# Second attention: one transposed unit per step, bank 7 at every second unit, and the plain copy in front of the high part

## The chip, the cores and the metric

One core of a Trainium2 chip. The metric is the device time of one execution in microseconds, median of several runs.

## The reference

Two pre-norm layers on 2 x 1024 tokens of width 256, each an attention and a mixture of experts. The change is in the second attention: 16 query heads of 128 + 64 (rotated) channels, keys and values from a latent of width 64, causal softmax.

```python
qkv = hidden_states @ Wqkv
q, c_kv = jnp.split(qkv, [NH * D_QK], axis=-1)
k = (c_kv @ Wk_up).reshape(b, s, NKV, D_QK)
v = (c_kv @ Wv_up).reshape(b, s, NKV, D_V)
q = jnp.concatenate([q_nope, _rope(q_rope, s)], axis=-1)
k = jnp.concatenate([k_nope, _rope(k_rope, s)], axis=-1)
scores = jnp.einsum('bqhd,bkhd->bhqk', q, k) * scale
scores = jnp.where(causal[None, None], scores, jnp.finfo(scores.dtype).min)
probs = jax.nn.softmax(scores, axis=-1)
out = jnp.einsum('bhqk,bkhd->bqhd', probs, v).reshape(b, s, NH * D_V)
return out @ Wo
```

## The kernel before

The second attention runs 8 rounds (one batch row and one group of four heads each) of two head pairs `p`, and a pair has 16 units `s`: 128 queries of one head, against 128 to 1024 keys. In a unit TensorE makes the scores in banks 0 to 3, VectorE their negated row maximum, ScalarE the exponentials; some units later TensorE turns the 128 x 128 tiles of probabilities into banks 4 and 5, ScalarE empties bank 4 and VectorE bank 5, and TensorE multiplies them with the latent values into bank 6. Bank 7 (`psX`) serves one use at a time: 512-token chunks of the next queries and keys (`Qa0`, `K0`, ...), absorbed weights (`A`, `V`) and output rows (`O0` to `O3`). A chunk is copied plain by ScalarE, rotated by VectorE and GpSimd, summed by GpSimd, and split by ScalarE (high part) and GpSimd (low part). Each engine goes through the same steps in its own fixed order, taken from the tables `TURN_AT`, `VALUES_AT`, `SUMS_AT`, `NORMED_AT` and `X1_AT`; a step of 16 or more falls into the next pair.

Of the kernel before, what the change touches and what calls it, by code (L numbers as in the profile page):

```python
# [131 lines left out]

TURN_AT = {}
for _u in range(16):
    TURN_AT.setdefault(_u + (3 if _u < 8 else 2), []).append(_u)

VALUES_AT = {8: (0, 0, 2), 12: (1, 0, 4), 16: (2, 0, 6), 19: (3, 0, 4), 21: (3, 4, 8)}
VALUES_END = {8: 0, 12: 1, 16: 2, 21: 3}

SUMS_AT = {5: 0, 9: 1, 13: 2, 17: 3}  # L140
NORMED_AT = {11: 0, 14: 1, 18: 2, 23: 3}

X1_AT = [{0: "O1", 2: "Qa0", 3: "Qb0", 5: "O2", 7: "Qa1", 8: "Qb1", 10: "O3", 13: "V"},
         {0: "A", 1: "K0", 3: "Qa0", 4: "Qb0", 6: "K1", 8: "Qa1", 9: "Qb1", 14: "O0"}]
CHUNKS = [["Qa0", "Qb0", "Qa1", "Qb1"], ["K0", "Qa0", "Qb0", "K1", "Qa1", "Qb1"]]
CHUNKS_STEP, CHUNKS_FRONT = 10, 6
NTILE = 48
# [21 lines left out]
def build(nc, **A):  # L169
    ctx = ExitStack()  # L170
    with ctx:
        def sb(name, shape, dt=F32):
            return ctx.enter_context(nc.sbuf_tensor(name, shape, dt))
# [17 lines left out]
        before = sb("before", [P, P])  # L191
# [29 lines left out]
        V = ph("V", [P, NT, D])  # L221
# [120 lines left out]
        def uses(p, kind):  # L342

            def has(use):
# [6 lines left out]
                return kind != 7 or p == 0 or use == "O0"  # L351
            return {s: use for s, use in X1_AT[p].items() if has(use)}

# [3 lines left out]
        def chunk_index(n, p, use):  # L357
            return CHUNKS_FRONT + CHUNKS_STEP * n + (4 * p + CHUNKS[p].index(use))
# [161 lines left out]
        def _(pool):  # L520
# [46 lines left out]
            def attention1():  # L567
                pool.wait_ge(moe[0]["added"], 2 * NT)
                nc.gpsimd.memset(r2[:], 0.0).then_inc(a1["made"], 1)

                def where(p, use, par):
                    lo = int(use[-1]) * QC
                    if use[0] == "K":
                        return KH[:, par, lo:lo + QC], KL[:, par, lo:lo + QC]
                    h = "ab".index(use[1])
                    return QH[:, p, h, lo:lo + QC], QL[:, p, h, lo:lo + QC]

                def summed(c, at, use):
                    cols = slice(int(use[-1]) * QC, int(use[-1]) * QC + QC)
                    pool.wait_ge(a1["plain"], c + 1)  # L580
                    if not (isinstance(c, int) and c < 2):
                        pool.wait_ge(a1["split"], c - 1)
                    nc.gpsimd.tensor_tensor(F[:, at % 2, :], r1[:, at % 2, :], rope[:, 0, cols], ALU.mult).then_inc(a1["cosined"], 1)  # L583
                    pool.wait_ge(a1["roped"], c + 1)
                    pool.wait_ge(a1["cosined"], c + 1)
                    nc.gpsimd.tensor_tensor(F[:, at % 2, :], F[:, at % 2, :], r2[:, at % 2, :], ALU.add).then_inc(a1["summed"], 1)  # L586

                def low_part(c, at, p, use, par):
                    high, low = where(p, use, par)
                    pool.wait_ge(a1["hi_ready"], c + 1)  # L590
                    nc.gpsimd.tensor_tensor(low, F[:, at % 2, :], high.bitcast(F32), ALU.subtract).then_inc(a1["split"], 1)

                def normalise(n, p, j):

                    m = 2 * n + p
                    pool.wait_ge(a1["evac"], 4 * m + j + 1)
                    pool.wait_ge(a1[f"nb{j % 2}"], 64 * m + 32 * (j // 2 + 1))
                    nc.gpsimd.tensor_tensor(oN1[:, p, j * 2 * P:(j + 1) * 2 * P], oR1[:, j % 2, :], NB1[:, j % 2, :], ALU.mult).then_inc(a1["normed"], 1)

                def pair(n, p, b, kind):  # L600
                    turns = uses(p, kind)
                    for s in range(16):
                        if s + 16 in NORMED_AT and not (kind == 0 and p == 0):
                            normalise(n - 1 if p == 0 else n, 1 - p, NORMED_AT[s + 16])
                        if s in NORMED_AT:
                            normalise(n, p, NORMED_AT[s])
                        before = turns.get(s - 2)
                        if before in CHUNKS[p]:
                            low_part(chunk_index(n, p, before), CHUNKS[p].index(before), 1 - p, before, 1 - b)
                        now = turns.get(s)  # L610
                        if now in CHUNKS[p]:
                            summed(chunk_index(n, p, now), CHUNKS[p].index(now), now)

                for c, use in enumerate(CHUNKS[1]):
                    if c:
                        low_part(c - 1, c - 1, 0, CHUNKS[1][c - 1], 0)
                    summed(c, c, use)
                low_part(5, 5, 0, CHUNKS[1][5], 0)
                pair(0, 0, 0, 0)
                pair(0, 1, 0, 0)  # L620
                with pool.Fori(0, 3) as k:
                    for p in range(2):
                        pair(2 * k + 1, p, 1, "odd")
                    for p in range(2):
                        pair(2 * k + 2, p, 0, "even")
                pair(7, 0, 1, 7)
                pair(7, 1, 1, 7)
                normalise(7, 1, 2)
                normalise(7, 1, 3)
# [8 lines left out]
        def _(act):  # L638
# [105 lines left out]
            def attention1():  # L744
# [6 lines left out]
                def plain(c, at, bank):  # L751

                    act.wait_ge(a1["chunked"], c + 1)
                    if not (isinstance(c, int) and c < 2):
                        act.wait_ge(a1["summed"], c - 1)
                    nc.scalar.activation(r1[:, at % 2, :], bank, ACT.Copy).then_inc(a1["plain"], 1)  # L756

                def high_part(c, at, p, use, par):
                    lo = int(use[-1]) * QC
                    high = KH[:, par, lo:lo + QC] if use[0] == "K" else QH[:, p, "ab".index(use[1]), lo:lo + QC]  # L760
                    act.wait_ge(a1["summed"], c + 1)
                    nc.scalar.activation(high, F[:, at % 2, :], ACT.Copy).then_inc(a1["hi_ready"], 1)
# [26 lines left out]
                def pair(n, p, b, kind):  # L789
                    last = kind == 0 and p == 0  # L790
                    turns = uses(p, kind)
                    for s in range(16):
                        if not last:
                            for u in TURN_AT.get(s + 16, ()):
                                take_turned(n - 1 if p == 0 else n, 1 - p, u)
                        for u in TURN_AT.get(s, ()):
                            take_turned(n, p, u)
                        probs(n, p, s)
                        if s + 16 in VALUES_END and not last:
                            evac(n - 1 if p == 0 else n, 1 - p, VALUES_END[s + 16])  # L800
                        if s in VALUES_END:
                            evac(n, p, VALUES_END[s])
                        before = turns.get(s - 2)
                        if before in CHUNKS[p]:
                            high_part(chunk_index(n, p, before), CHUNKS[p].index(before), 1 - p, before, 1 - b)
                        now = turns.get(s)
                        if now in CHUNKS[p]:
                            plain(chunk_index(n, p, now), CHUNKS[p].index(now), psX)

                for c, use in enumerate(CHUNKS[1]):  # L810
                    plain(c, c, front_bank(c))
# [13 lines left out]
                        pair(2 * k + 2, p, 0, "even")  # L825
                pair(7, 0, 1, 7)
                pair(7, 1, 1, 7)
                for u in (14, 15):
                    take_turned(7, 1, u)
                for j in (2, 3):  # L830
                    evac(7, 1, j)
# [6 lines left out]
        def _(dve):  # L838
# [295 lines left out]
            def attention1():  # L1134
# [84 lines left out]
                        pair(2 * k + 2, p, 0, "even", k + 1)  # L1219
                pair(7, 0, 1, 7, 3)  # L1220
                pair(7, 1, 1, 7, 3)
                for u in (14, 15):
                    take_turned(7, 1, u)
                reciprocals(7, 1, 3)
                for j in (1, 2, 3):
# [11 lines left out]
        def _(pe):  # L1237
# [281 lines left out]
            def attention1():  # L1519
# [97 lines left out]
                def pair(n, p, b, kind, g):  # L1617
# [5 lines left out]
                    for s in range(16):  # L1623
# [9 lines left out]
                        if not first:  # L1633
                            for u in TURN_AT.get(s + 16, ()):
                                turned(n0, p0, u)
                            if s + 16 in VALUES_AT:
                                values(n0, p0, b0, *VALUES_AT[s + 16])
                        for u in TURN_AT.get(s, ()):
                            turned(n, p, u)
                        if s in VALUES_AT:  # L1640
                            values(n, p, b, *VALUES_AT[s])
                        use = turns.get(s)
# [45 lines left out]
                        pair(2 * k + 2, p, 0, "even", k + 1)  # L1688
                pair(7, 0, 1, 7, 3)
                pair(7, 1, 1, 7, 3)  # L1690
                for s in range(16, 22):
                    for u in TURN_AT.get(s, ()):
                        turned(7, 1, u)
                    if s in VALUES_AT:
                        values(7, 1, 1, *VALUES_AT[s])
                for j in (1, 2, 3):
# [68 lines left out]
```

## Time and profile before

| | before |
|---|---|
| time, median of 3 runs | 2004.12 us (1996.85 to 2005.5) |
| profiled execution, its own time | 2001.28 us |
| span of the profiled execution | 1999.4 us |
| TensorE busy | 1710.6 us (86%) |
| VectorE busy | 1033.7 us (52%) |
| ScalarE busy | 755.0 us (38%) |
| GpSimd busy | 512.9 us (26%) |
| mean granted clock of TensorE | 0.924 |

The shares are averages over four stages; the second attention's row maxima run from 893.7 to 1676.5 us of the span.

### The profile page before, as it was taken

What the parts mean: (1) busy time and instruction counts of PE and PEld (TensorE: products, weight loads), DVE (VectorE), ACT (ScalarE), POOL (GpSimd) and SP (SyncE); (2) the same over time, 40 slices, a digit from 0 to 9 for tenths busy, and PEclk for the clock granted to TensorE, in tenths of its full rate; (3) what the DMA queues carried; (4) which work ended last, traced back from release to release, by engine and by line L of the source; (5) the groups of instructions that cost most, each with busy time, mean ns of one, the idle gap of its engine ahead of it and who ended that gap; (6) DMA issues with size and microseconds to landing.
All of it is one profiled execution on the core that took longest, in us unless ns stands there. A gap on an engine that the chain in (4) does not pass through costs nothing.

```text
span 1999.4 us, 30561 instructions
## 1 busy us (share of the span) xinstructions
PE 1710.6 (86%) x9200; PEld 1130.1 (57%) x9201; DVE 1033.7 (52%) x2013; ACT 755.0 (38%) x1646; POOL 512.9 (26%) x504
## 2 busy tenths in 40 slices
PE   4888888898879899568899989998999996889991
PEld 3544454454567566335666656665666675666660
DVE  6655655665355222645656565656565652542223
ACT  1034333344422222126454545554555552222220
POOL 2000000000005000654535443534354530060006
PEclk9699999999959899769999999999999998699995
DMA  4233321233362222400210021001100101622224
GB/s 126 55 90 85 91 63 44 69 84 90 127 196 71 80 89 87 143 3 9 34 17 12 12 36 17 12 12 36 17 12 12 34 12 14 196 85 78 90 81 129
DMA packets 114528, 127.39 MB, mean 64 GB/s; under 512 B 52908, under 2 KB 98092, under 8 KB 113420
## 3 DMA queue, kind: packets, MB, share of 16 engines
q1 hardware_dynamic: 108268, 109.12, 21.3%
q0 software_dynamic: 6144, 16.79, 2.6%
q8 instruction: 65, 1.06, 0.3%
q14 instruction: 51, 0.42, 0.1%
HBM read 62.54 MB, written 29.49 MB: 46 GB/s over the span
## 4 chain that ended last, share of the span: by engine, by line
PE 63%; DVE 13%; issue 8%; DMA 7%; POOL 6%; ACT 2%; SPq 1%; DVEq 0%; ACTq 0%; POOLq 0%
PE PS L1441 8%; PE PS L1587 8%; PE PS L1477 6%; PE PS L1612 5%; PE PS L1599 5%; PE PS L1542 4%; PE PS L1270 4%; DVE MXP L908 3%; POOL slots L556 3%; PE PS L1562 3%; PE PS L1306 3%; PE PS L1290 3%; PE PS L1351 2%; DMA rows<-rc 2%; PE PS L1330 1%
## 5 line engine op out<-in xcount | busy, mean ns | idle before, releaser
L1150 DVE TENSOR_REDUCE mneg<-PS 128x1 f32<-128x128 f32 (+7 forms) x256 | 193.3, 756 | 251.1 <-PE PS L1590 248.7
L659 ACT ACTIVATE PT<-PS 128x1024 f32<-128x1024 f32 (+1 forms) x192 | 153.7, 809 | 220.7 <-PE PS L1294 132.1
L770 ACT ACTIVATE P<-PS,mneg 128x128 f32<-128x128 f32 (+7 forms) x256 | 189.7, 741 | 100.8 <-DVE mneg L1150 98.5
L908 DVE TENSOR_REDUCE MXP<-PS 128x4 f32<-128x512 f32 x288 | 188.9, 687 | 41.5 <-PE PS L1272 40.0
L1599 PE MATMUL PS<-ident,P 128*128 128x128 f32 x1152 | 177.7, 280 | 36.7 <-DVE PT L1157 29.1
L1270 PE MATMUL PS<-KS,QS 128*128 128x512 f32 (+3 forms) x384 | 154.4, 457 | 29.7 <-DVE MXP L908 17.9
L778 ACT ACTIVATE PT<-PS 128x512 f32<-128x512 f32 (+1 forms) x192 | 104.3, 543 | 192.7 <-PE PS L1599 191.7
L1477 PE MATMUL PS<-W,hT 88*128 (+1 forms) x640 | 170.4, 389 | 3.6 <-ACT hT L718 1.8
L1587 PE MATMUL PS<-KH,QH 128*128 128x512 f32 (+3 forms) x384 | 158.2, 467 | 12.0 <-issue 8.6
L706 ACT ACTIVATE sg<-PS 128x176 f32<-128x176 f32 x160 | 50.8, 318 | 302.9 <-PE PS L1441 302.9
L1542 PE MATMUL PS<-XT,WQ 128*128 128x512 f32 x256 | 136.0, 657 | 32.9 <-ACT r L756 22.2
L1599 PEld LDWEIGHTS PS<-ident,P 128*128 128x128 f32 x1152 | 126.1, 143 | 54.0 <-DVE PT L1157 35.8
L583 POOL TENSOR_TENSOR F<-r,rope 128x512 f32<-128x512 f32 x80 | 117.1, 1464 | 151.2 <-ACT r L756 151.2
L1009 DVE TENSOR_TENSOR hb<-sg,PS 128x176 f32<-128x176 f32 x160 | 54.0, 338 | 188.5 <-PE PS L1464 130.3
L1441 PE MATMUL PS<-W,xTs 128*128 x384 | 139.7, 487 | 9.2 <-issue 9.0
L563 POOL DMA_INDIRECT yg<-outs,slot x64 | 61.6, 963 | 327.1 <-DMA outs<-ys 308.1
L1612 PE MATMUL PS<-PT,CA 128*64 128x256 f32 (+1 forms) x1280 | 142.7, 365 | 0.8 <-DVE PT L1157 0.8
L1290 PE MATMUL PS<-QS,KS 128*128 128x512 f32 (+2 forms) x384 | 119.4, 397 | 12.9 <-DMA QS<-mh 12.6
L586 POOL TENSOR_TENSOR F<-F,r 128x512 f32<-128x512 f32 x80 | 103.0, 1288 | 86.2 <-DVE r L1143 85.2
L556 POOL DMA_INDIRECT slots<-XN,slot x64 | 62.4, 975 | 238.7 <-DVE slot L1076 219.8
L1477 PEld LDWEIGHTS PS<-W,hT 88*128 88x128 f32 x640 | 109.8, 191 | 22.2 <-issue 12.6
L1270 PEld LDWEIGHTS PS<-KS,QS 128*128 128x128 f32 x384 | 78.8, 207 | 74.3 <-DVE MXP L908 59.5
(159 smaller groups left out, 3027.7 us busy)
## 6 DMA issues: line engine op xcount, KB each, us to landing
W<-in_w_dram SPq DMA_DIRECT2D x6, 2816.0 KB
QS<-QKs SPq DMA_DIRECT2D x128, 128.0 KB, 2.4
KS<-QKs SPq DMA_DIRECT2D x128, 128.0 KB, 2.4
xs<-slots SPq DMA_DIRECT2D x96, 128.0 KB, 2.0
outs<-ys SPq DMA_DIRECT2D x96, 128.0 KB, 1.7
NB<-rows SPq DMA_DIRECT2D x128, 64.0 KB, 3.5
slots<-zeros SPq DMA_DIRECT2D x1, 6144.0 KB, 20.4
wqn<-in_wqn_dram SPq DMA_DIRECT2D x5, 512.0 KB, 4.5
```

The costliest lines, as they stand in the source:

```text
L659: nc.scalar.activation(PT[:, s % 4, :, lo:QC], PS[:, 2 * (s % 2):2 * (s % 2) + 2, lo:QC], ACT.Exp, scale=0.25).then_inc(a0["probs"], 1)
L770: nc.scalar.activation(P1[:, s % 4, 0:unit_width(s)], scored, ACT.Exp, bias=mneg1[:, s % 4:s % 4 + 1], accum_out=sum1[:, j % 2, 2 * h + i: ...
L908: nc.vector.reduce_max(MXP[:, h, 4 * u:4 * u + 4], PS[:, 4 + i % 2, :].rearrange("p (b k) -> p b k", k=P), AXX).then_inc(a0["max_taken"], 1)
L1150: nc.vector.reduce_max(mneg1[:, s % 4:s % 4 + 1], scored, AXX, negate=True).then_inc(a1["maxed"], 1)
L1270: last = nc.tensor.matmul(out, QS[:, par, h, qt * P:(qt + 1) * P], KS[:, par, h, k0 * P:(k0 + blocks) * P], start=True, stop=not diag)
L1290: last = nc.tensor.matmul(PS[:, bank, wide(lo):QC], KS[:, par, h, kt * P:(kt + 1) * P], QS[:, par, h, qc * QC + wide(lo):(qc + 1) * QC], s ...
L1441: last = nc.tensor.matmul(PS[:, b, 0:2 * HID], x[kc], w[kc], start=(kc == 0), stop=(kc == 1))
L1477: last = nc.tensor.matmul(PS[:, 6 + b, 0:D], hT[:, b, half, :], w[half], start=(half == 0), stop=(half == 1))
L1542: last = nc.tensor.matmul(bank, WQ[:, heads + "ab".index(use[1]), kc, :], XT[:, kc, lo:lo + QC], start=(kc == 0), stop=(kc == 1))
L1587: nc.tensor.matmul(PS[:, bank, at:at + width], q[:, p, h, queries], k[:, b, k0:k0 + width], start=start, stop=(q is QL and bank != parts[- ...
L1599: last = nc.tensor.transpose(PS[:, 4 + t % 2, k * P:(k + 1) * P], P1[:, u % 4, (k0 + k) * P:(k0 + k + 1) * P], ident[:])
L1612: last = nc.tensor.matmul(psO[64 * h:64 * h + 64, lo:2 * P], CA[:, b * TB + kt, :], PT1[:, j % 2, h, kt, lo:2 * P], start=(kt == 0), stop= ...
```

## The change

All units are turned three steps behind their scores (before, units 8 to 15 two steps behind). The values of the last block, their evacuation and its normalisation come one step later. Bank 7 is used at even steps only. A chunk's high part (ScalarE) and low part (GpSimd) come three steps behind the chunk instead of two, and ScalarE makes a step's plain copy ahead of the older chunk's high part.

```diff
--- before.py
+++ after.py
@@ -132,16 +132,16 @@
 
 TURN_AT = {}
 for _u in range(16):
-    TURN_AT.setdefault(_u + (3 if _u < 8 else 2), []).append(_u)
-
-VALUES_AT = {8: (0, 0, 2), 12: (1, 0, 4), 16: (2, 0, 6), 19: (3, 0, 4), 21: (3, 4, 8)}
-VALUES_END = {8: 0, 12: 1, 16: 2, 21: 3}
+    TURN_AT.setdefault(_u + 3, []).append(_u)
+
+VALUES_AT = {8: (0, 0, 2), 12: (1, 0, 4), 16: (2, 0, 6), 20: (3, 0, 4), 22: (3, 4, 8)}
+VALUES_END = {8: 0, 12: 1, 16: 2, 22: 3}
 
 SUMS_AT = {5: 0, 9: 1, 13: 2, 17: 3}
-NORMED_AT = {11: 0, 14: 1, 18: 2, 23: 3}
-
-X1_AT = [{0: "O1", 2: "Qa0", 3: "Qb0", 5: "O2", 7: "Qa1", 8: "Qb1", 10: "O3", 13: "V"},
-         {0: "A", 1: "K0", 3: "Qa0", 4: "Qb0", 6: "K1", 8: "Qa1", 9: "Qb1", 14: "O0"}]
+NORMED_AT = {11: 0, 14: 1, 18: 2, 24: 3}
+
+X1_AT = [{0: "O1", 2: "Qa0", 4: "Qb0", 6: "O2", 8: "Qa1", 10: "O3", 12: "Qb1", 14: "V"},
+         {0: "A", 2: "K0", 4: "Qa0", 6: "Qb0", 8: "K1", 10: "Qa1", 12: "Qb1", 14: "O0"}]
 CHUNKS = [["Qa0", "Qb0", "Qa1", "Qb1"], ["K0", "Qa0", "Qb0", "K1", "Qa1", "Qb1"]]
 CHUNKS_STEP, CHUNKS_FRONT = 10, 6
 NTILE = 48
@@ -604,7 +604,7 @@
                             normalise(n - 1 if p == 0 else n, 1 - p, NORMED_AT[s + 16])
                         if s in NORMED_AT:
                             normalise(n, p, NORMED_AT[s])
-                        before = turns.get(s - 2)
+                        before = turns.get(s - 3)
                         if before in CHUNKS[p]:
                             low_part(chunk_index(n, p, before), CHUNKS[p].index(before), 1 - p, before, 1 - b)
                         now = turns.get(s)
@@ -800,12 +800,12 @@
                             evac(n - 1 if p == 0 else n, 1 - p, VALUES_END[s + 16])
                         if s in VALUES_END:
                             evac(n, p, VALUES_END[s])
-                        before = turns.get(s - 2)
-                        if before in CHUNKS[p]:
-                            high_part(chunk_index(n, p, before), CHUNKS[p].index(before), 1 - p, before, 1 - b)
                         now = turns.get(s)
                         if now in CHUNKS[p]:
                             plain(chunk_index(n, p, now), CHUNKS[p].index(now), psX)
+                        before = turns.get(s - 3)
+                        if before in CHUNKS[p]:
+                            high_part(chunk_index(n, p, before), CHUNKS[p].index(before), 1 - p, before, 1 - b)
 
                 for c, use in enumerate(CHUNKS[1]):
                     plain(c, c, front_bank(c))
@@ -825,7 +825,7 @@
                         pair(2 * k + 2, p, 0, "even")
                 pair(7, 0, 1, 7)
                 pair(7, 1, 1, 7)
-                for u in (14, 15):
+                for u in (13, 14, 15):
                     take_turned(7, 1, u)
                 for j in (2, 3):
                     evac(7, 1, j)
@@ -1219,7 +1219,7 @@
                         pair(2 * k + 2, p, 0, "even", k + 1)
                 pair(7, 0, 1, 7, 3)
                 pair(7, 1, 1, 7, 3)
-                for u in (14, 15):
+                for u in (13, 14, 15):
                     take_turned(7, 1, u)
                 reciprocals(7, 1, 3)
                 for j in (1, 2, 3):
@@ -1688,7 +1688,7 @@
                         pair(2 * k + 2, p, 0, "even", k + 1)
                 pair(7, 0, 1, 7, 3)
                 pair(7, 1, 1, 7, 3)
-                for s in range(16, 22):
+                for s in range(16, 23):
                     for u in TURN_AT.get(s, ()):
                         turned(7, 1, u)
                     if s in VALUES_AT:
```

## Rows read from the trace of the kernel before

**Rows 1.** Windows: each engine's busy time in 100 us of the loop.
```profile
core 0: us, PE busy (x) PEld busy (x) DVE busy (x) ACT busy (x) POOL busy (x), PEclk, DMA share, GB/s
1400.00:1500.00 100.00, 93.30 (x580) 65.32 (x582) 61.73 (x94) 52.42 (x119) 45.47 (x39) 1.00 0.09 14
```

**Rows 2.** Waits, 893 to 1700 us: us in total, times, longest us.
```profile
PE PS L1599 <- DVE PT L1157: 29.1, 16, 9.0
...
PE PS L1542 <- ACT r L756: 19.3, 9, 3.2
...
PE PS L1542 <- DVE X L1178: 9.9, 14, 1.1
```

**Rows 3.** Timeline, 1310 to 1350 us: start, duration, instruction, [idle before <-releaser].
```profile
1317.86 0.68 DVE L1143 TENSOR_TENSOR r<-r,rope 32x512 f32<-32x512 f32 x1
...
1320.19 0.33 PE L1599 MATMUL PS<-ident,P 128*128 128x128 f32 x1 [1.80 <-DVE PT L1157]
...
1334.11 1.23 DVE L1150 TENSOR_REDUCE mneg<-PS 128x1 f32<-128x1024 f32 x1 [0.95 <-PE PS L1590]
```

## The prediction

> The change acts only in the second attention, whose 16 head pairs of 16 units take about 783 of the 2001 us. There TensorE sets the pace: in 100 us of the steady loop it is busy 93.3 us and VectorE 61.7, ScalarE 52.4 [rows 1]. What can be won is TensorE's remaining idle time. It has three named causes [rows 2]: transposes waiting for VectorE to empty bank 5 (29.1 us), projections into bank 7 waiting for ScalarE's plain copy (19.3 us), and for VectorE's addition of output rows (9.9 us). Together 58.3 us.
>
> The change removes, adds and shortens no instruction; it moves them. At unit 10 the kernel now turns units 7 and 8, both into bank 5, while VectorE still has rotations in front of the second copy: 1.80 us idle [rows 3]. With three units everywhere, one unit is turned at each step, and this wait goes. Bank 7 is used at adjacent units in several places (2 and 3, 7 and 8); at every second unit, the copy or addition has a whole unit's TensorE work to finish in, and the plain copy no longer stands behind a high part that waits for GpSimd. So most of the second and third wait goes as well. All three lie on the path, since TensorE does the same work and only its gaps close.
>
> Not all returns. The 9.0 us at one place is probably no matter of order. Values and projections now both fall on even units, so odd units are light, and the last rotation comes at unit 13, beside the widest row maxima (1.23 us each, a rotation half 0.68 us [rows 3]). I put new waits and what stays at 22 us: 58 - 22 = 36 us, so 2004 - 36 = 1968 us.
>
> The strongest way to slower: VectorE at units 13 to 15 becomes the limit, 1.23 + 2 x 0.68 + a copy against a light TensorE unit of about 2.3 us, so that about 1 us is lost in four or more units of each of the 16 pairs, 64 us against 58 won plus disturbed DMA timing: 2015 us.
>
> Predicted 1970 us, range 1950 to 1996; faster by over 0.5% 0.80, within 0.5% 0.14, slower by over 0.5% 0.06.

## The result and the profile after

The kernel after took 1947.26 us (median of 4 runs, 1942.16 to 1949.55) against 2003.92 us before (4 runs of it now, 1996.85 to 2005.5): ratio 0.972, 95% interval 0.969 to 0.9751. It is 56.7 us faster; 34 were forecast, and the range ended at 1950. The profiled executions differ by 51.7 us (1949.55 against 2001.28), and their spans likewise (1947.7 against 1999.4).

Nearly all of that lies in the second attention. Here is the window from its first score matmul to about 1 us behind its last, of the kernel before:

```profile
core 0: us, PE busy (x) PEld busy (x) DVE busy (x) ACT busy (x) POOL busy (x), PEclk, DMA share, GB/s
886.30:1677.50 791.20, 713.20 (x4348) 499.40 (x4348) 469.30 (x698) 404.48 (x915) 349.55 (x293) 0.97 0.11 18
```

and of the kernel after, with the same columns:

```profile
886.80:1626.80 740.00, 701.99 (x4341) 494.34 (x4341) 441.77 (x697) 402.52 (x914) 342.72 (x293) 0.97 0.13 20
```

The stage is 51.2 us shorter. TensorE's idle time fell from 791.2 - 713.2 = 78.0 us to 38.0 us, so 40.0 us are closed gaps; the other 11.2 us are less busy time for the same matmuls (the trace of after lacks the records of 7 more transposes than that of before, which is worth under 1 us). VectorE was busy for 27.5 us less, with no instruction taken away. Both answer to [rows 1].

The waits of TensorE from 893 to 1700 us, after (us in total, times, longest us), answer to [rows 2]:

```profile
PE PS L1587 <- issue: 13.3, 2, 7.7
PE PS L1599 <- DVE PT L1157: 9.3, 4, 6.7
PE PS L1562 <- POOL oN L598: 8.0, 2, 5.2
...
PE PS L1587 <- ACT P L770: 2.5, 5, 1.0
```

The two lines of waits ahead of the chunks' matmuls (L1542, 29.2 us together before) are not there any more; what is left of them is 1.7 us at 891 us, ahead of this window, where the kernel before waited 2.9 us. The wait for bank 5 is down from 29.1 to 9.3 us, 6.7 of it at one place. The wait marked "issue", at the start of the loop body, is one thing that grew: 13.3 us in two places.

VectorE by line and form in the stage, before (count | busy us, mean ns | idle before, releaser):

```profile
L1142 DVE TENSOR_TENSOR r<-r,rope 32x512 f32<-32x512 f32 x76 | 88.1, 1159 | 25.0 <-ACT r L756 23.2
L1143 DVE TENSOR_TENSOR r<-r,rope 32x512 f32<-32x512 f32 x76 | 82.5, 1086 | 1.0
```

and after:

```profile
L1142 DVE TENSOR_TENSOR r<-r,rope 32x512 f32<-32x512 f32 x76 | 81.0, 1066 | 15.8 <-ACT r L756 12.8 <-issue 0.9
L1143 DVE TENSOR_TENSOR r<-r,rope 32x512 f32<-32x512 f32 x76 | 63.8, 840 | 1.0
```

The two halves of a chunk's rotation are the same instructions, and they account for 170.6 - 144.8 = 25.8 of VectorE's 27.5 us. [rows 3] has one of 0.68 us; the means show that many take much longer, and that the change made fewer of them long.

### The profile page after: what moved, and what is told of

Read it like the earlier page. It is cut to its first block, busy times and chain, and to the rows that moved or that the text cites. A ratio compares the mean times of both kernels' runs of the same rounds, so it can differ in the third digit from the quotient of the medians.

```text
span 1947.7 us, 30564 instructions
## 1 busy us (share of the span) xinstructions
PE 1696.0 (87%) x9200; PEld 1121.9 (58%) x9201; DVE 1007.0 (52%) x2013; ACT 753.7 (39%) x1646; POOL 506.4 (26%) x504
## 4 chain that ended last, share of the span: by engine, by line
PE 63%; DVE 10%; DMA 9%; POOL 8%; issue 8%; SPq 2%; ACT 1%; DVEq 0%; POOLq 0%; ACTq 0%
PE PS L1441 8%; PE PS L1587 7%; PE PS L1477 6%; PE PS L1612 6%; PE PS L1599 5%; PE PS L1542 5%; PE PS L1270 4%; DMA rows<-rc 3%; DVE MXP L908 3%; POOL slots L556 3%; PE PS L1306 3%; PE PS L1562 3%; PE PS L1290 3%; PE PS L1351 2%; POOL yg L563 2%
## 5 line engine op out<-in xcount | busy, mean ns | idle before, releaser
L1270 PE MATMUL PS<-KS,QS 128*128 128x512 f32 (+3 forms) x384 | 155.3, 460 | 29.1 <-DVE MXP L908 16.9
L1587 PE MATMUL PS<-KH,QH 128*128 128x512 f32 (+3 forms) x384 | 155.2, 458 | 20.9 <-issue 13.3
L1542 PE MATMUL PS<-XT,WQ 128*128 128x512 f32 x256 | 129.0, 628 | 3.1 <-ACT r L756 3.0
L583 POOL TENSOR_TENSOR F<-r,rope 128x512 f32<-128x512 f32 x80 | 108.8, 1360 | 82.0 <-ACT r L756 79.5
```

The source lines that it names most:

```text
L1270: last = nc.tensor.matmul(out, QS[:, par, h, qt * P:(qt + 1) * P], KS[:, par, h, k0 * P:(k0 + blocks) * P], start=True, stop=not diag)
L1542: last = nc.tensor.matmul(bank, WQ[:, heads + "ab".index(use[1]), kc, :], XT[:, kc, lo:lo + QC], start=(kc == 0), stop=(kc == 1))
L1587: nc.tensor.matmul(PS[:, bank, at:at + width], q[:, p, h, queries], k[:, b, k0:k0 + width], start=start, stop=(q is QL and bank != parts[- ...
```

## Why a rotation takes 0.7 or 1.8 us, read from the two traces

The timeline of the kernel before, ahead of one of its 2.45 us waits (start us, duration us, instruction, [idle before <-releaser]):

```profile
1357.50 2.52 POOL L591 TENSOR_TENSOR QL<-F,QH 128x512 fp32r<-128x512 f32 x2
...
1358.75 1.82 DVE L1142 TENSOR_TENSOR r<-r,rope 32x512 f32<-32x512 f32 x1 [0.84 <-ACT r L756]
...
1359.98 1.72 POOL L583 TENSOR_TENSOR F<-r,rope 128x512 f32<-128x512 f32 x1
...
1360.58 1.67 DVE L1143 TENSOR_TENSOR r<-r,rope 32x512 f32<-32x512 f32 x1
...
1362.28 0.82 DVE L1150 TENSOR_REDUCE mneg<-PS 128x1 f32<-128x640 f32 x1
...
1363.14 0.79 ACT L770 ACTIVATE P<-PS,mneg 128x640 f32<-128x640 f32 x1 [3.37 <-DVE mneg L1150]
...
1364.19 0.63 ACT L762 ACTIVATE KH<-F 128x512 fp32r<-128x512 f32 x1
1364.71 0.60 ACT L756 ACTIVATE r<-PS 128x512 f32<-128x512 f32 x1
```

GpSimd's low parts (L591) run until 1360.02. The first rotation half, alone 0.69 us, ends at 1360.57. GpSimd's cosine product (L583), alone 1.27 us, takes 1.72 us, and the second half again ends 0.55 us after it. The two engines take turns; they do not share. The whole trace says the same: of the 160 rotation halves of the kernel before, the 60 that began with GpSimd idle took 0.68 to 0.69 us each, and of the 100 that began while a GpSimd operation ran, 92 ended 0.55 us after that operation (within 0.01 us).

So VectorE reaches the row maximum of unit 8 some 2.1 us late, ScalarE's exponentials idle 3.37 us for it, and behind them stand the high part and at last the plain copy that TensorE waits for (2.45 us). The high part itself does not wait for GpSimd here: the sum that it reads ended at 1363.60, and it starts at 1364.19, right behind ScalarE's other work.

The Trainium skill, page "SBUF — State Buffer", section "Who interferes with whom", says that a VectorE instruction with two inputs in SBUF contends with a GpSimd instruction that reads SBUF, and that the pair of ports is held for a whole instruction. By that rule, the trace agrees: 0.69 us became 1.82, and 1.27 us became 1.72.

## The experiments

I divide the change into three parts: the *turns* (all units three steps behind, with the later last values), *bank 7* (the new places), and the *copy* part (plain copy ahead of the high part, and high and low part three steps behind). Beside the first four kernels below, the kernel before took 2012.71 us, and beside the last three 2012.74 us, against 2003.92 us beside the kernel after. So ratios to the kernel before are compared, not times.

**turns_only**: the kernel before with the turns alone.

```diff
-    TURN_AT.setdefault(_u + (3 if _u < 8 else 2), []).append(_u)
+    TURN_AT.setdefault(_u + 3, []).append(_u)
-VALUES_AT = {..., 19: (3, 0, 4), 21: (3, 4, 8)}
+VALUES_AT = {..., 20: (3, 0, 4), 22: (3, 4, 8)}
```

> The kernel before with the first part alone: every unit turned three steps behind its scores, and the last values, their evacuation and normalisation one step later. Theory of separate gaps: the waits for bank 5 go (1.80 + 0.77 us in each of 8 rounds, 20.6 us), and with more transposes between the output rows and the next chunk also the waits for VectorE's addition (1.06 + 0.38 us a round, some 10 us), while the 2.45 us wait for the plain copy stays in each round: 2004 - 30 = 1974 us. Rival, that the spacing of bank 7 carries the gain and the bank 5 wait is only moved: 1990 us or more.

Measured: 1984.53 us, ratio 0.9853 (0.9837 to 0.987), 28 us faster. Its waits of TensorE in the stage:

```profile
PE PS L1542 <- ACT r L756: 23.6, 17, 3.2
PE PS L1599 <- DVE PT L1157: 12.4, 9, 7.8
PE PS L1562 <- POOL oN L598: 12.3, 4, 5.8
```

Most of the bank 5 wait goes (29.1 to 12.4 us, 7.8 of it at one place) and the wait for the added rows too (9.9 us before, too small to be listed now); the wait for the plain copy stays (19.3 to 23.6 us). The theory of separate gaps holds for this part.

**bank7_and_copy**: the kernel after with the turns undone (the diff above, reversed).

> The kernel after with the first part undone: units 8 to 15 are again turned two steps behind, with the old steps of the last values; bank 7 at every second unit, the plain copy ahead, and the three-step lag of high and low part are kept. Theory of separate gaps: the 2.45 us wait for the plain copy goes (19.6 us), the bank 5 wait at unit 10 stays but is smaller, about 0.9 us a pair, since no rotation stands in front of that row maximum: 1972 us. Rival, that both halves of the change are needed for either gain: 1985 us or more.

Measured: 2002.85 us (10 runs), ratio 0.9945 (0.9923 to 0.9968), only 10 us faster. Its waits of TensorE in the stage:

```profile
PE PS L1599 <- DVE PT L1157: 48.7, 17, 10.8
PE PS L1587 <- issue: 10.3, 2, 5.7
PE PS L1542 <- DVE X L1178: 7.2, 7, 1.1
```

The plain copy is waited for only once any more (1.7 us), but the wait for bank 5 grew from 29.1 to 48.7 us. My expectation of 0.9 us a pair missed: its timeline at unit 10 shows why.

```profile
1309.51 1.29 POOL L591 TENSOR_TENSOR QL<-F,QH 128x512 fp32r<-128x512 f32 x1
...
1309.91 1.43 DVE L1142 TENSOR_TENSOR r<-r,rope 32x512 f32<-32x512 f32 x1
...
1310.75 1.72 POOL L583 TENSOR_TENSOR F<-r,rope 128x512 f32<-128x512 f32 x1
1311.36 1.66 DVE L1143 TENSOR_TENSOR r<-r,rope 32x512 f32<-32x512 f32 x1
...
1313.05 0.96 DVE L1150 TENSOR_REDUCE mneg<-PS 128x1 f32<-128x768 f32 x1
1313.92 0.68 DVE L1157 COPY PT<-PS 128x512 f32<-128x512 f32 x1
...
1314.66 0.48 PE L1599 MATMUL PS<-ident,P 128*128 128x128 f32 x1 [3.27 <-DVE PT L1157]
```

With bank 7 free at odd units, TensorE goes through unit 9 quickly and is at the second use of bank 5 while VectorE is still held up by GpSimd in unit 9's rotation. The second and third part without the first trade one wait for another; here the rival theory comes out. That this is how the wait grew is read from the timeline; no run takes GpSimd's work out of this kernel.

**turns_and_copy**: the kernel after with `X1_AT` of before.

> The kernel after with the old places of bank 7's uses (adjacent units again); turns three behind, plain copy ahead, three-step lag of high and low part kept. Theory of spacing: the high part in front was only 0.63 us of the 2.45 us wait; the rest is that the plain copy stands behind the exponentials of a unit whose row maximum waited for a rotation of 3.5 us, so the wait stays at about 1.8 us a round: 1967 us. Theory of order: the wait goes with the order, 1950 us.

Measured: 1988.22 us, ratio 0.9885 (0.9869 to 0.9902). The wait for the plain copy shrank to 5.7 us (0.8 us where it had been 2.45), so both theories had the size wrong; but the bank 5 wait came back, to 30.7 us. At one of its places the trace has this:

```profile
1260.04 1.27 POOL L591 TENSOR_TENSOR KL<-F,KH 128x512 fp32r<-128x512 f32 x1
...
1260.36 1.51 DVE L1142 TENSOR_TENSOR r<-r,rope 32x512 f32<-32x512 f32 x1
...
1261.46 1.55 POOL L583 TENSOR_TENSOR F<-r,rope 128x512 f32<-128x512 f32 x1
...
1261.88 1.68 DVE L1143 TENSOR_TENSOR r<-r,rope 32x512 f32<-32x512 f32 x1
...
1264.80 0.33 PE L1599 MATMUL PS<-ident,P 128*128 128x128 f32 x1 [1.99 <-DVE PT L1157]
```

With chunks at adjacent units, a lag of three puts the low part of an older chunk beside the rotation after all, and the copy of bank 5 behind that rotation is late. The ratio is a little above that of the turns alone (0.9853; the intervals just overlap): with chunks at adjacent units the copy part brings nothing.

**turns_and_bank7**: the kernel after with ScalarE's old order and the lag of two.

```diff
-                        now = turns.get(s)
-                        if now in CHUNKS[p]:
-                            plain(...)
-                        before = turns.get(s - 3)
+                        before = turns.get(s - 2)
                         if before in CHUNKS[p]:
                             high_part(...)
+                        now = turns.get(s)
+                        if now in CHUNKS[p]:
+                            plain(...)
```

> The kernel after with ScalarE's old order and lag: the high part of the chunk two steps older stands ahead of the plain copy, and the low part too comes two steps behind. Theory of spacing: with a whole unit to spare the plain copy may come late at no cost, within 5 us of the kernel after, 1950 us. Theory of order: the plain copy now stands behind a high part that waits for GpSimd's sum at nearly every use, which comes back as a TensorE wait of 1 us or more at many of the 80 chunks: 1970 us or more.

Measured: 1975.73 us, ratio 0.9806 (0.9789 to 0.9822), against 0.972 of the whole change: the copy part is worth almost 1% here. (The profiled execution took 1988.59 us, the longest of the five.) Neither theory had the way of it. TensorE's wait for plain copies is 7 us in all, not one at many chunks, and what grew is VectorE's time: rotations of 183.4 us in sum from 880 to 1700 us (175.6 before, 147.9 after), and after that waits for bank 5 (17.3 us) and for the exponentials (10.5 us).

**order_kept** and **lag_kept**: the copy part halved. In the first only the plain copy stays ahead (`turns.get(s - 2)` for both parts), in the second only the lag of three stays (the high part again ahead).

> The kernel after with a lag of two steps again for high and low part; ScalarE's plain copy stays ahead of the high part. Theory of stretched rotations: GpSimd's low part stands again ahead of the cosine product of the next chunk, so that both run beside VectorE's rotations; these take about 180 us in sum as with the whole third part undone (after: 148), and the time stays near that kernel's, ratio to before 0.978 to 0.984. Rival, that the order of ScalarE's copies is what counts: ratio 0.975 or less, with the rotations still slow.

> The kernel after with the high part again ahead of the plain copy on ScalarE, but both high and low part three steps behind. Theory of stretched rotations: GpSimd's order is that of after, the rotations take about 150 us in sum, and the high part no longer waits when its turn comes: ratio to before 0.970 to 0.976. Rival, that ScalarE's order counts: 0.979 or more.

Measured: order_kept 1970.99 us, ratio 0.9812 (0.9765 to 0.9858), rotations 182.3 us; lag_kept 1962.92 us, ratio 0.9765 (0.9718 to 0.9813), rotations 155.5 us, with their bank 5 waits at 23.3 and 10.6 us. The lag moves GpSimd's low part behind the next chunk's cosine product, and it is the lag that shortens the rotations. The two halves of a rotation from 880 to 1700 us, of order_kept and then of lag_kept:

```profile
L1143 DVE TENSOR_TENSOR r<-r,rope 32x512 f32<-32x512 f32 x78 | 95.8, 1228 | 1.1
L1142 DVE TENSOR_TENSOR r<-r,rope 32x512 f32<-32x512 f32 x77 | 86.5, 1124 | 16.4 <-ACT r L756 13.4 <-issue 0.9
...
L1142 DVE TENSOR_TENSOR r<-r,rope 32x512 f32<-32x512 f32 x77 | 84.2, 1094 | 15.8 <-ACT r L756 12.8 <-issue 0.9
L1143 DVE TENSOR_TENSOR r<-r,rope 32x512 f32<-32x512 f32 x77 | 71.3, 926 | 1.1
```

By time alone the two intervals overlap, so the share of each half in the time is not settled. The rotations and the waits for bank 5 side with the lag; but in lag_kept TensorE waits 17.5 us for GpSimd's normalised output, against 6.0 in order_kept and 8.0 in the kernel after (its ratio of 0.9765 is above the 0.972 of the whole change, which lies just inside its interval).

**short_gpsimd**: the kernel before, its order and places untouched, with two of GpSimd's three operations on a chunk cut to 64 of 512 columns.

```diff
+                    w = QC if isinstance(c, int) and c < 16 else 64
-                    nc.gpsimd.tensor_tensor(F[:, at % 2, :], r1[:, at % 2, :], rope[:, 0, cols], ALU.mult)
+                    nc.gpsimd.tensor_tensor(F[:, at % 2, 0:w], r1[:, at % 2, 0:w], rope[:, 0, cols.start:cols.start + w], ALU.mult)
...
-                    nc.gpsimd.tensor_tensor(low, F[:, at % 2, :], high.bitcast(F32), ALU.subtract)
+                    nc.gpsimd.tensor_tensor(low[:, 0:w], F[:, at % 2, 0:w], high.bitcast(F32)[:, 0:w], ALU.subtract)
```

> The kernel before, with GpSimd's cosine product and low part made for 64 of their 512 columns from the third pair on, the rest of the columns left as they stand (this part of the computation is left out). Places and order are those of before. Theory of stretched rotations: the two rotation halves fall to 0.69 us each, about 110 us in sum against 176, and most of the waits for bank 5 (29 us) and for the plain copy (22 us) go: ratio to before 0.978 to 0.985. Rival, that the places themselves make the gaps (two units turned at step 10, bank 7 at adjacent units): the waits stay within 10 us of their sum, ratio 0.992 or more.

Measured: 1985.42 us, ratio 0.9873 (0.9837 to 0.991), 27 us faster. It lies between the two expectations, and so do its waits (lines are two higher in this file):

```profile
PE PS L1601 <- DVE PT L1159: 28.2, 16, 8.4
...
PE PS L1544 <- DVE X L1180: 9.9, 14, 1.1
...
PE PS L1544 <- ACT r L758: 4.8, 3, 3.2
```

The rotations fell from 175.6 to 121.4 us, and the wait for the plain copy from 19.3 to 4.8 us: none of the six waits of about 2.45 us in the steady loop is left (one of 3.2 us ahead of them stays, where GpSimd's operations had their full width). The waits for bank 5 (29.1 to 28.2 us) and for the added rows (9.9 to 9.9 us) did not move. The same place as above, in this kernel:

```profile
1346.55 0.32 POOL L584 TENSOR_TENSOR F<-r,rope 128x64 f32<-128x64 f32 x1 [0.17 <-ACT r L758]
1346.80 0.69 DVE L1144 TENSOR_TENSOR r<-r,rope 32x512 f32<-32x512 f32 x1
...
1347.50 0.68 DVE L1145 TENSOR_TENSOR r<-r,rope 32x512 f32<-32x512 f32 x1
1348.22 0.82 DVE L1152 TENSOR_REDUCE mneg<-PS 128x1 f32<-128x640 f32 x1
...
1350.64 0.60 ACT L758 ACTIVATE r<-PS 128x512 f32<-128x512 f32 x1
```

So each theory holds for some waits: the plain copy is late because rotations are stretched by GpSimd; in the kernel before, bank 5 and the added rows are late because of where the work stands.

## Why the prediction fell short

The main cause of the outcome is what was forecast: TensorE does the same work with fewer gaps. In the profiled executions its idle time in the second attention fell from 78.0 to 38.0 us, and the three named waits for bank 5, the plain copy and the added output rows from 58.3 to 9.3 us. The largest single part is the turning of one unit at each step: alone on the kernel before it gave a ratio of 0.9853, 28 of 2013 us, and with it alone undone the kernel after had a ratio of 0.9945 in place of 0.972. The direction was right; the size was not, 34 us forecast against 56.7 measured, and the steps that failed are these.

- *The sum: 58 - 22 = 36 us.* For gaps alone this was close, 40.0 us: what stayed of the three waits and what came anew was about 18 us, where 22 were put. But the sum held that TensorE's busy time stays as it is, and this is the term that failed: busy time fell from 713.2 to 702.0 us in the stage, 11.2 us that the sum had at zero. A matmul of a chunk, for example, took 621 ns in the mean instead of 646 (240 of them, 5.6 us). The larger part is the clock: of the busy time, 42.4 us lay in stretches at half the clock before and 30.8 us after, and work there takes twice as long (the matmuls of a chunk start 0.85 us apart instead of 0.43), which makes 5.8 us. Most of the rest is probably the ends of busy stretches. A chunk's matmul has a record of 0.59 us, of which 0.16 lie under the next one when no gap follows; TensorE's idle stretches fell from 64 to 38, and 26 x 0.16 = 4.2 us (an estimate). Of the 56.7 us, the profiled pair shows 51.7; the last 5 us lie in the spread between executions.
- *That the 9.0 us at one place are probably no matter of order.* Near: 6.7 us of bank 5 wait still stand at one place of the kernel after.
- *New waits, as rotations would stand beside the widest row maxima.* These did not come. TensorE's waits for exponentials in front of scores are 2.5 us in the whole stage. The strongest way to slower, VectorE as the limit at units 13 to 15 with 64 us lost there, had no part in the outcome. What did grow is the wait at the start of the loop body, from 8.6 to 13.3 us, and the one for GpSimd's normalised output, from 5.7 to 8.0 us.
- *The cause of the 19.3 us for the plain copy.* It was put down to bank 7 at adjacent units and to a high part in front of the copy that waits for GpSimd. The high part is 0.6 us of a wait of 2.45, and it did not wait for GpSimd where the timeline was read. The rest is VectorE's rotation, 0.69 us a half alone and up to 1.82 us while GpSimd works on its own operands; it delays a row maximum, the exponentials, and then the copy. With two of GpSimd's operations cut to an eighth of their columns and everything in its old place, the wait fell from 19.3 to 4.8 us and the kernel was 27 us faster (ratio 0.9873). The prediction counted a rotation half as 0.68 us, from one row, where the mean was 1.1 us.
- *The cause of the 9.9 us for the added rows.* It too was put down to adjacent uses of bank 7, but output rows and the next chunk already stood two units apart. Moving bank 7's uses without the turns left 7.2 us of it. The turns alone removed it: their trace has transposes between the output rows and the chunk behind them, where TensorE had only scores before.
- *That with one unit turned at each step the wait for bank 5 goes, and that the parts add up.* For the bank 5 wait the step held in the main: with the turns alone it fell from 29.1 to 12.4 us. But the parts do not add up. The turns alone gave 1.5%, the other two parts without them 0.55%, all three together 2.8%. Without the turns, new places for bank 7 (and the copy part) raise the wait for bank 5 from 29.1 to 48.7 us: units without a chunk are short for TensorE, and by the timeline it arrives at bank 5 while VectorE is in a rotation. With the turns and the copy part, but bank 7 in its old places, that wait is 30.7 us and the ratio 0.9885. The last 0.9% came from the copy part (ratio 0.9806 without it, 0.972 with it), which was forecast as a relief for ScalarE. It shortened VectorE's rotations, 183.4 to 147.9 us in sum, because GpSimd's low part no longer stands ahead of the cosine product: with the lag of three alone the rotations took 155.5 us, with the new order of ScalarE's copies alone 182.3 us. How the 0.9% is shared between the two is open, as their ratios (0.9765 and 0.9812) have overlapping intervals.

## What to carry to other kernels

Before pricing a move by an instruction's duration, compare its shortest, median and longest duration: here a spread of 0.69 to 1.82 us for one shape meant that another engine took part, and part of the time came back by ordering that other engine's work. Waits that stand on one chain (a bank, a copy, a row maximum) are not separate prizes; a part that gives 0.55% alone can be worth more than twice that once the wait behind it is gone. And when gaps of a pacing engine close, its busy time can fall too: here by 11.2 us beside 40.0 us of gaps, about half of it because less work fell into stretches at half the clock.

## What the runs showed of the hardware that was not expected

VectorE and GpSimd take turns on whole instructions when VectorE reads two operands from SBUF: 0.69 us became up to 1.82 while GpSimd operations that read SBUF ran. Row maxima, which read PSUM, kept their duration (0.82 us for 640 columns, with GpSimd at work or not).

TensorE's clock fell after idle gaps of about 2 us, but not after all of them. In the kernel before, the stretch from 1320 us follows a wait of 1.80 us, the one from 1365 us holds a wait of 2.45 us, and the last two follow a wait of 1.80 us and hold one of 2.46 us (columns as in the windows above, the granted clock third from the end):

```profile
1320.00:1325.00 5.00, 4.81 (x17) 3.88 (x18) 0.42 (x2) 1.08 (x3) 3.07 (x3) 0.66 0.04 3
...
1365.00:1370.00 5.00, 4.64 (x12) 2.58 (x13) 3.03 (x2) 2.17 (x5) 4.37 (x4) 0.66 0.22 27
...
1425.00:1430.00 5.00, 4.84 (x27) 4.10 (x27) 1.79 (x5) 2.04 (x5) 3.05 (x3) 1.00 0.00 0
1469.00:1474.00 5.00, 3.98 (x19) 2.54 (x19) 4.54 (x4) 2.80 (x7) 4.38 (x4) 1.00 0.07 7
```

A mean of 0.66 says that part of the stretch ran at 1.2 instead of 2.4 GHz. Between 960 and 1610 us of the kernel before, six such stretches stand behind waits of 1.8 to 3.2 us; in the kernel after there is one up to that time, behind a wait of 2.85 us for GpSimd's normalised output. But the kernel after has longer gaps at the start of the loop body (7.7 and 5.5 us; 4.4 and 4.2 before), and these lower the clock for longer (6.8 to 10.2 us at a time against 3.4). The sums over all stretches at half the clock in the stage, before and then after:

```profile
sum 54.61, PE 42.38 PEld 28.24 DVE 19.86 ACT 14.77 POOL 26.48; mean PE 3.85 PEld 2.57 DVE 1.81 ACT 1.34 POOL 2.41
...
sum 47.61, PE 30.81 PEld 21.32 DVE 15.46 ACT 12.00 POOL 19.89; mean PE 6.16 PEld 4.26 DVE 3.09 ACT 2.40 POOL 3.98
```

So the time at 1.2 GHz fell by only 7.0 us, but more of it now falls on idle time, and the busy time in it fell by 11.6 us. Why those gaps at the loop's start reach 8.9 us in one of the kernels here and 4.4 us in the kernel before stays open.
